# Moving half of a depthwise convolution, and one column pair's decays and scaled products, to GpSimd

**Profile.** One profiled execution on the slowest core, in us unless ns is written; L12 is line 12 of the kernel. 1 busy time (PEld: TensorE's weight loads), 2 busy tenths in 40 slices (PEclk: granted clock), 3 DMA queues, 4 the chain that ended last, 5 costly groups with the idle time before them and its releaser, 6 DMA issues.

```text
span 281.9 us, 5406 instructions; the slowest of 8 cores (278.1 to 281.9 us)
## 1 busy us (share of the span) xinstructions
PE 246.9 (88%) x2164; PEld 165.1 (59%) x2164; DVE 104.8 (37%) x318; ACT 81.6 (29%) x223; POOL 31.0 (11%) x99
## 2 busy tenths in 40 slices
PE   0389999997799989889799989998799999999992
PEld 0368555554455555555466555555455689999740
DVE  0613121431142224224122434321133368859752
ACT  1104121222013112212211112123202246776552
POOL 7200000000000000000000001300000096000000
PEclk9999999999799999999999999999979999999998
DMA  6999999999999999999999999999999960000004
GB/s 129 313 322 332 297 345 328 328 346 329 336 341 328 343 334 331 336 346 338 325 336 342 331 344 335 335 336 341 334 315 329 263 204 7 2 2 1 2 0 150
DMA packets 12857, 75.67 MB, mean 268 GB/s; under 512 B 1696, under 2 KB 2080, under 8 KB 4896
## 3 DMA queue, kind: packets, MB, share of 16 engines
q1 hardware_dynamic: 12832, 75.32, 80.9%
HBM read 74.27 MB, written 1.05 MB: 267 GB/s over the span
## 4 chain that ended last, share of the span: by engine, by line
DMA 51%; PE 42%; ACT 2%; DVE 1%; issue 1%; SPq 1%; ACTq 0%
DMA K<-ctx 48%; PE CT_PS L1071 16%; DMA X<-x 3%; PE S_PS L1299 2%; PE CT_PS L1193 2%; PE S_PS L1093 2%; PE CTX_PS L1132 1%; PE GEN_PS L1299 1%; PE GEN_PS L1154 1%; ACT XN L1019 1%; PE C_PS L1098 1%; PE PT_PS L1106 1%; PE CTX_PS L1335 1%; PE S_PS L1200 1%; PE S_PS L1064 1%
## 5 line engine op out<-in xcount | busy, mean ns | idle before, releaser
L1071 PE MATMUL CT_PS<-K,WKV 128*64 128x256 f32 x1024 | 126.9, 391 | 16.4 <-DMA K<-ctx 15.8
L1071 PEld LDWEIGHTS CT_PS<-K,WKV 128*64 128x64 f32 x1024 | 73.6, 139 | 51.8 <-issue 13.4
L493 DVE TENSOR_REDUCE NEGMAX<-S_PS 128x1 f32<-128x257 f32 x32 | 13.5, 421 | 95.5 <-PE S_PS L1093 95.5
L877 ACT ACTIVATE PR<-S_PS,NEGMAX 128x257 f32<-128x257 f32 x32 | 15.3, 477 | 102.6 <-DVE NEGMAX L493 102.6
L870 ACT COPY CT<-CT_PS 128x256 f32<-128x256 f32 x32 | 12.0, 374 | 51.7 <-PE CT_PS L1071 51.7
L414 POOL COPY PL<-PR 128x1 f32<-128x1 f32 x32 | 5.9, 186 | 185.5 <-DVE PR L503 185.5
L1093 PE MATMUL S_PS<-CT,QB 128*128 128x257 f32 x64 | 21.7, 421 | 0.1
L1093 PEld LDWEIGHTS S_PS<-CT,QB 128*128 128x128 f32 x64 | 9.6, 190 | 9.8 <-issue 9.4
L509 DVE TENSOR_TENSOR PD<-PT_PS,CONSTS 32x512 f32<-32x512 f32 x7 | 4.8, 679 | 27.4 <-PE PT_PS L1113 27.4
L1132 PE MATMUL CTX_PS<-PT,C 128*64 128x64 f32 x256 | 14.5, 234 | 0.0
L1106 PE MATMUL PT_PS<-CONSTS,PR 128*128 128x128 f32 x64 | 14.0, 300 | 0.1
(11 more groups left out here) (269 smaller groups left out, 283.0 us busy)
## 6 DMA issues: line engine op xcount, KB each, us to landing
K<-ctx SPq DMA_DIRECT2D x62, 1024.0 KB, 26.7
K<-ctx SPq DMA_DIRECT2D x4, 512.0 KB, 26.8
X<-x SPq DMA_DIRECT2D x2, 512.0 KB, 6.7
out<-XN SPq DMA_DIRECT2D x4, 256.0 KB, 2.3
WA<-wa SPq DMA_DIRECT2D x1, 784.0 KB, 27.6
TAPB<-taps SPq DMA_DIRECT2D x1, 616.0 KB, 20.3
WQ<-wq SPq DMA_DIRECT2D x1, 512.0 KB, 8.7
WQK<-wqk SPq DMA_DIRECT2D x1, 512.0 KB, 9.9
```

What stands on the lines that cost most here:

```text
L493: V.reduce_max(NEGMAX[:, i % 2:i % 2 + 1], S_PS[i % 2][:, 0:NKV], AX.X, negate=True).then_inc(max_made, 1)
L877: A.activation(PR[:, i % 2, :], S_PS[i % 2][:, 0:NKV], ACT.Exp, bias=NEGMAX[:, one], scale=1.0, accum_out=SUMS[:, one]).then_inc(exp_made, 1)
L1071: last = mm(CT_PS[i % 2][c * LKV:(c + 1) * LKV, 0:KMAIN], WKV[:, e, :], K[:, i % SLOTS, e, c, :], start=e == 0, stop=e == EC - 1)
```

**Timings so far.**

| what | us |
|---|---|
| kernel time, median of 2 runs | 284.02 |
| the profiled execution: its own time | 283.68 |
| its span, slowest core (all 8: 278.1 to 281.9) | 281.9 |
| layer 0, first dt matmul to first dt matmul of layer 1 | 235.90 to 252.17 |
| filter of the second channels, pair 1, layer 0 and layer 1 (14 matmuls each) | 241.81 and 258.08 |
| busy in 236 to 240: PE, DVE, ACT, POOL | 4.00, 3.63, 3.89, 1.61 |
| busy in 240 to 244: PE, DVE, ACT, POOL | 4.00, 3.56, 2.13, 0.00 |
| busy in 244 to 248: PE, DVE, ACT, POOL | 4.00, 2.80, 3.96, 0.00 |

**Task.**

```python
x = x + attention(layernorm(x), ctx)         # 64 steps x 32 columns x 1024
h = gelu(layernorm(x) @ w_down.T + b_down)   # 1024 -> 128
h = hydra(h); h = hydra(h)                   # two layers, below
x = x + mix_and_up(h)
x = x + experts(layernorm(x))

def hydra(u):                                # u: columns x 64 steps x 128
    z, xBC, dt2 = split(u @ in_w.T)          # z: 256, xBC: 256 + 32, dt2: 2 x 4 heads
    dt_fw, dt_bw = softplus(dt2 + dt_bias)
    xBC = silu(causal_conv(xBC, conv_w, conv_b))   # depthwise, 7 taps along the 64 steps
    xs, B, C = split(xBC)                    # 256, 16, 16 channels
    # a scan forward and one backward with decay exp(dt * -exp(A_log)), input dt * x * B, output by C
    y = scan_fw(xs, dt_fw, B, C) + scan_bw(xs, dt_bw, B, C)
    y = y + xs * (xs @ fcD_w.T + D)
    yz = y * silu(z)
    return (yz * rsqrt(mean(yz ** 2) + 1e-5) * norm_w) @ out_w.T
```

**Change tried.** TensorE projects the second channels of pair 1 without taps (`X1_PS[1]`), ScalarE copies them into a row padded with zeros (`X1P`), and GpSimd filters them: one product of 7 windows of 128 elements with their taps, and three additions of 384, 256 and 128 elements a partition. GpSimd then makes pair 1's decays, scaled products and their sum, which VectorE made. GpSimd's sums for the bias row, which stood ahead of layer 0, come after its layer 0 work. On VectorE `skip_factors(y, 0)` moves up before `scaled_products(y, 0)`. On ScalarE the silu of the first channels now precedes both silus of the second.

```diff
+            pool.memset(X1P[:, :], 0.0)
...
-            pool.wait_ge(mid_w_loaded, 48)
-            pool.wait_ge(wn_made, 1)
-            products = WSUM[:, :, :].rearrange("p e n -> p (e n)")[:, 0:EC * NOUT].rearrange("p (e n) -> p e n", n=NOUT)
-            pool.tensor_tensor(products, WN[:, :, :], BUPC[:, :].unsqueeze(2).broadcast_to([P, EC, NOUT]), ALU.mult).then_inc(wsum_step, 1)
-            n = EC // 2
-            for step in range(1, WSUM_STEPS + 1):
-                pool.wait_ge(wsum_step, WSUM_STEPS + step)
-                pool.tensor_tensor(products[:, 0:n, :], products[:, 0:n, :], products[:, n:2 * n, :], ALU.add).then_inc(wsum_step, 1)
-                n //= 2
+            def bias_row():
...
+                pool.wait_ge(down_kept, 2)
...
+            def second_conv(y):
+
+                pool.wait_ge(x1_kept, y + 1)
+                if y == 0:
+                    pool.wait_ge(ct_filled, PAIRS)
+                step = CONV1_STEPS * y
+                padded = X1P[:, :]
+                windows = bass.AP(padded.tensor, padded.offset, [list(padded.ap[0]), [1, TAPS], [L + TAPS - 1, GB], [1, L]])
+                pool.tensor_tensor(TERMS.rearrange("p k (b l) -> p k b l", l=L), windows,
+                                   small("conv1").unsqueeze(2).unsqueeze(3).broadcast_to([P, TAPS, GB, L]), ALU.mult).then_inc(conv1_step, 1)
+                pool.wait_ge(conv1_step, step + 1)
+                pool.tensor_tensor(TERMS[:, 0:3, :], TERMS[:, 0:3, :], TERMS[:, 3:6, :], ALU.add).then_inc(conv1_step, 1)
+                pool.wait_ge(conv1_step, step + 2)
+                pool.tensor_tensor(TERMS[:, 0:2, :], TERMS[:, 0:2, :], TERMS[:, 2:7:4, :], ALU.add).then_inc(conv1_step, 1)
+                pool.wait_ge(conv1_step, step + 3)
+                pool.tensor_tensor(TERMS[:, 0, :], TERMS[:, 0, :], TERMS[:, 1, :], ALU.add).then_inc(conv1_step, 1)
+
+            for y in range(LAYERS):
+                second_conv(y)
+                g = GROUPS - 1
+                pool.wait_ge(ad_made, y + 1)
+                pool.tensor_tensor(DEC[:, g, :, :, :], *decays_and_reach(g), ALU.mult).then_inc(dec_made[g], 1)
+                pool.wait_ge(gm_made, y + 1)
+                pool.tensor_tensor(GH[:, g, :, :, :], *sizes_and_products(g), ALU.mult).then_inc(gh_made[g], 1)
+                pool.wait_ge(gh_made[g], y + 1)
+                pool.tensor_tensor(GH[:, g, 0, :, :], GH[:, g, 0, :, :], GH[:, g, 1, :, :], ALU.add).then_inc(gs_step[g], 1)
+                if y == 0:
+                    bias_row()
...
-                for g in range(GROUPS):
-                    decays(y, g)
+                decays(y, 0)
                 reaching_products(y)
+                skip_factors(y, 0)
                 scaled_products(y, 0)
                 both_ways(y, 0)
-                skip_factors(y, 0)
                 skip_diagonals(y, 0)
-                scaled_products(y, 1)
-                both_ways(y, 1)
                 skip_factors(y, 1)
...
+                act.wait_ge(x1_projected, y + 1)
+                A.copy(X1P[:, :].rearrange("p (b l) -> p b l", b=GB)[:, :, TAPS - 1:], by_step(X1_PS[1][:, 0:GT])).then_inc(x1_kept, 1)
                 act.wait_ge(sp_step, SP_STEPS * y + 2)
...
-                second_part(0)
                 act.wait_ge(conv_step, TAPS * (y + 1))
                 A.activation(XS[:, 0, :], CONV[:, :], ACT.Silu).then_inc(xs_made, 1)
-                second_part(1)
+                act.wait_ge(x1_filled, y + 1)
+                A.activation(XS[:, 1, tokens(0)], X1_PS[0][:, 0:GT], ACT.Silu, bias=small("cbias", 1)).then_inc(x1_made, 1)
+                act.wait_ge(conv1_step, CONV1_STEPS * (y + 1))
+                A.activation(XS[:, 1, tokens(1)], TERMS[:, 0, :], ACT.Silu, bias=small("cbias", 1)).then_inc(x1_made, 1)
                 A.preload_act_table_set(LN_EXP)
...
+                mm(X1_PS[1][:, 0:GT], INW[:, DIN + P:2 * DIN], U[:, y, of(1), :].rearrange("p b l -> p (b l)"), start=True, stop=True).then_inc(x1_projected, 1)
...
-                for g in range(GROUPS):
-                    if g == 1:
-                        products(y)
-                    filtered([X1_PS[g][:, 0:GT]], 0, P, y, [g]).then_inc(x1_filled[g], 1)
+                filtered([X1_PS[0][:, 0:GT]], 0, P, y, [0]).then_inc(x1_filled, 1)
+                products(y)
```

More of the change, by code:

```diff
@@ L51 @@
 SP_STEPS = 8
+CONV1_STEPS = 4
 NE, R = 4, 16
@@ L72 @@
 CONST = {"ident": P, "segf": P, "segb": P, "reach": WAYS * L, "own": L, "tri": NE * NE}
-SMALL = {"conv0": TAPS, "cbias": FT + 1, "drow": NH, "fcd": FT * NH, "normw": FT, "bdown": 1, "dtb": NH, "alog": NH, "gate": 1}
+SMALL = {"conv0": TAPS, "conv1": TAPS, "cbias": FT + 1, "drow": NH, "fcd": FT * NH, "normw": FT, "bdown": 1, "dtb": NH, "alog": NH, "gate": 1}
 def spans(widths):
@@ L149, in program @@
         SHIFTS, DIAG = sb("SHIFTS", [P, 2]), sb("DIAG", [P, P])
+        X1P = sb("X1P", [P, GB * (L + TAPS - 1)])
         U = sb("U", [P, LAYERS + 1, NB, L])
@@ L171, in program @@
         CONV, XS, SZ, DEC, GH, RS = carve((PAIRS - 4) % SLOTS, [(TOK,), (FT, TOK), (FT, TOK), (GROUPS, WAYS, NH, L), (GROUPS, WAYS, NH, L), (GROUPS, GT)])
-        W, DG, GM, XT, YZ, SQ = carve((PAIRS - 3) % SLOTS, [
-            (GROUPS, NH, L), (GROUPS, NH, L), (GROUPS, WAYS, L), (GROUPS, DIN), (GROUPS, FT, GT), (GROUPS, FT, GT)])
+        W, DG, GM, XT, YZ, SQ, TERMS = carve((PAIRS - 3) % SLOTS, [
+            (GROUPS, NH, L), (GROUPS, NH, L), (GROUPS, WAYS, L), (GROUPS, DIN), (GROUPS, FT, GT), (GROUPS, FT, GT), (TAPS, GT)])
         FREE_SLOT = PAIRS % SLOTS
@@ L251, in program @@
         sp_step, sp_exp, sp_ln, ad_made, dec_made = sem("sp_step"), sem("sp_exp"), sem("sp_ln"), sem("ad_made"), sems("dec_made")
+        x1_projected, x1_kept, conv1_step = sem("x1_projected"), sem("x1_kept"), sem("conv1_step")
         conv_step, bc_made, x1_made, xs_made, z_made = sem("conv_step"), sem("bc_made"), sem("x1_made"), sem("xs_made"), sem("z_made")
-        gs_step, gh_made, x1_filled, xt_filled, seg_filled = sems("gs_step"), sems("gh_made"), sems("x1_filled"), sems("xt_filled"), sems("seg_filled")
-        gm_filled, gm_made, gd_made, dg_made = sem("gm_filled"), sem("gm_made"), sems("gd_made"), sems("dg_made")
+        gs_step, gh_made, xt_filled, seg_filled = sems("gs_step"), sems("gh_made"), sems("xt_filled"), sems("seg_filled")
+        x1_filled = sem("x1_filled")
+        gm_filled, gm_made, gd_made, dg_made = sem("gm_filled"), sem("gm_made"), sem("gd_made"), sem("dg_made")
         xt_made, seg_exp, w_made = sems("xt_made"), sems("seg_exp"), sems("w_made")
@@ L430, in _ @@
             shifts(1)
-            pool.wait_ge(mid_w_loaded, 48)
-            pool.wait_ge(wn_made, 1)
-            products = WSUM[:, :, :].rearrange("p e n -> p (e n)")[:, 0:EC * NOUT].rearrange("p (e n) -> p e n", n=NOUT)
-            pool.tensor_tensor(products, WN[:, :, :], BUPC[:, :].unsqueeze(2).broadcast_to([P, EC, NOUT]), ALU.mult).then_inc(wsum_step, 1)
-            n = EC // 2
-            for step in range(1, WSUM_STEPS + 1):
-                pool.wait_ge(wsum_step, WSUM_STEPS + step)
-                pool.tensor_tensor(products[:, 0:n, :], products[:, 0:n, :], products[:, n:2 * n, :], ALU.add).then_inc(wsum_step, 1)
-                n //= 2
+            def bias_row():
+                pool.wait_ge(mid_w_loaded, 48)
+                pool.wait_ge(wn_made, 1)
+                pool.wait_ge(down_kept, 2)
+                products = WSUM[:, :, :].rearrange("p e n -> p (e n)")[:, 0:EC * NOUT].rearrange("p (e n) -> p e n", n=NOUT)
+                pool.tensor_tensor(products, WN[:, :, :], BUPC[:, :].unsqueeze(2).broadcast_to([P, EC, NOUT]), ALU.mult).then_inc(wsum_step, 1)
+                n = EC // 2
+                for step in range(1, WSUM_STEPS + 1):
+                    pool.wait_ge(wsum_step, WSUM_STEPS + step)
+                    pool.tensor_tensor(products[:, 0:n, :], products[:, 0:n, :], products[:, n:2 * n, :], ALU.add).then_inc(wsum_step, 1)
+                    n //= 2
@@ L688, in skip_factors @@
                 dve.wait_ge(xt_filled[g], y + 1)
-                V.tensor_tensor(GD[:, g, :], XT_PS[g][:, P:P + NH], small("drow"), ALU.add).then_inc(gd_made[g], 1)
+                V.tensor_tensor(GD[:, g, :], XT_PS[g][:, P:P + NH], small("drow"), ALU.add).then_inc(gd_made, 1)
             def skip_diagonals(y, g):
-                dve.wait_ge(gd_made[g], y + 1)
+                dve.wait_ge(gd_made, GROUPS * y + g + 1)
                 V.tensor_tensor(DG[:, g, :, :], GD[:, g, :].unsqueeze(2).broadcast_to([P, NH, L]),
-                                OWN.unsqueeze(1).broadcast_to([P, NH, L]), ALU.mult).then_inc(dg_made[g], 1)
+                                OWN.unsqueeze(1).broadcast_to([P, NH, L]), ALU.mult).then_inc(dg_made, 1)
             def scaled_products(y, g):
@@ L965, in _ @@
                 A.activation(SZ[:, :, :].rearrange("p k n -> p (k n)"), Z_PS[:, :], ACT.Silu).then_inc(z_made, 1)
-                def second_part(g):
```

(14 more changed lines are left out.)

**Effect.** Change in run time: +0.98%.

The changed kernel took 286.26 us (median of 24 runs) against 283.43 us for the kernel before (23 runs): a ratio of 1.0098, 95% interval 1.0077 to 1.0119. It is slower by about 2.8 us, and it lies outside the predicted range of 281.8 to 285.8 us.

What follows compares the result with a forecast made beforehand. TensorE was taken to bound both scan layers. A gain of 2.2 us there and a loss of 1.8 us at layer 0's bias row gave -0.4 us, so 283.6 us, range 281.8 to 285.8.

Steps and rivals of the forecast that it cites:

- a gain of 2.2 us on TensorE: Both scan layers: pair 1's filter leaves TensorE, estimated to gain 1.1 us per layer, 2.2 in all.
- a loss of 1.8 us at the bias row: Layer 0: TensorE waits in order for the bias row's sums, losing about 1.8 us and ending 0.7 late.
- TensorE bounds both layers: Both scan layers: TensorE always busy; 14 matmuls of about 1.8 us go, a projection of about 0.3 us comes.
- The turn then waits for ScalarE's silus: Turn to time: waits for ScalarE, whose silus come some 0.4 us later because of the new copy; gain 1.1 us per layer.
- GpSimd's speed: GpSimd's chain: products 2.0 to 2.3 ns an element, additions 2.7 to 5.2; filter 1.9 + 2.9 us with its gaps.
- The bias row's sums come late: Layer 0: sums of 3.7 us, now after GpSimd's chain, end near 249.8; TensorE wants them at about 248.0.
- the strongest way to the other side: Both layers: VectorE and GpSimd slow each other, chain 2.5 us longer each, pair 1's work and bias row late; 286.5 us.

**Why the prediction was wrong.**

It forecast 283.6 us, a change of -0.4 us, from a gain of 2.2 us on TensorE and a loss of 1.8 us at the bias row; measured was +2.8 us (286.26 against 283.43 us, ratio 1.0098).

The main cause: GpSimd's wide filter instructions held VectorE's small softplus steps, which stand between the taps of the other half of the filter. In layer 0 of the changed kernel a step on 16 elements took 1.40 us, until GpSimd's 896-element product ended. With GpSimd's filter cut to 4 of the 64 time steps the same softplus step took 0.17 us, the turn to time came 6.27 us after the layer's first product in place of 8.13, and the kernel took 0.9946 of the kernel before. With all the work left in and only the taps moved ahead of the softplus steps that had stood between them, the turn came after 6.28 us and the kernel took 1.0022.

The Trainium skill states the rule behind it on the page "SBUF — State Buffer", section "Who interferes with whom": VectorE's second pair of SBUF ports is GpSimd's only one, and where a VectorE instruction has two SBUF inputs and GpSimd's reads SBUF, or where VectorE uses both of its pairs for one tensor, the second to issue is blocked until the first has ended. The trace agrees: two steps with two SBUF inputs (0.77 and 0.45 us, for 0.17 each with the narrow filter) end 0.03 us after GpSimd's instructions, and the taps, with one operand in PSUM, kept their 0.46 us. The longest hold, of 1.40 us, is on a step with a single SBUF input, and no row shows whether it used both pairs.

Step by step:

- TensorE bounds both layers, and the change takes some 1.5 us a layer from it. Right up to the turn: with GpSimd's filter nearly gone, and the wait with it, the turn came 1.3 us earlier than in the kernel before (6.27 against 7.57 us after the layer's first product).
- The turn then waits for ScalarE's silus, which come 0.4 us later, and 1.1 us a layer is gained. This is the step that failed. It took VectorE's taps to end when they had ended before, since none was changed. They ended 7.28 us after the layer's first product in place of 5.04, and TensorE waited 1.9 us. The turn came 0.56 us later than before instead of 1.1 earlier in layer 0 (0.44 later in layer 1). A gain of 2.2 us became a loss of 1.0. ScalarE's new order has a small part in it: the silu that the turn waits for now stands behind that of the first channels, and ended 0.25 us after it (243.95 against 243.70). No run puts that order back.
- GpSimd's speed: the filter was priced at 4.8 us. Its four instructions took 1.69, 1.00, 0.73 and 0.46, and it was done 4.1 us after it began. The side that was watched, GpSimd, ran better than priced; the other side of the collision paid.
- The bias row's sums come late, TensorE waits, and layer 0 loses 1.8 us. Wrong mechanism: they ended at 250.30 and TensorE came for them at 251.39. They cost by holding VectorE (a product on 256 elements took 0.92 us for 0.41). With these sums moved ahead of the filter again, the stretch from the turn to layer 1 fell from 9.72 to 9.08 us and layer 0 from 17.85 to 16.52 and 16.82 us on the two cores without a drop of the clock. On the other six layer 0 took 18.5 to 19.7 us: there the filter or the sums held other steps, and the whole stayed at 1.0085.
- Not foreseen at all: TensorE's wait of 1.8 to 1.9 us before the turn brought a drop of its granted clock, to the lower of its two levels, on six of eight cores. With the wait filled by products whose results are not used, there was no drop on any core, and the layers took 17.85 and 17.13 us on all, against up to 18.5 and 18.3 in the changed kernel.
- The sentence on the strongest way to the other side had VectorE and GpSimd slowing each other all along, for 286.5 us. That they collide was right; that the time came out near it was luck, since it put the cost on GpSimd's chain (2.5 us longer a layer), on pair 1's decays and on the bias row coming late. GpSimd's filter ran in 4.1 us, shorter than priced, and the cost lay in VectorE's taps. The collision was put down as a tail, though the kernel before had shown it: GpSimd's additions on 483 elements took 2.52 us beside VectorE, those on 588 took 1.69 with VectorE nearly idle, and beside the last of the former the 16-element step that later took 1.40 us took 0.28 and ended 0.02 us after GpSimd.

The sum closes, for the cores without a drop of the clock, from lengths of stages (from a layer's first product to its turn to time, and from there to the layer's end): +0.56 and +0.44 us up to the turns in the two layers, +1.02 (9.72 less 8.70) and +0.44 (9.13 less 8.69) after them, 2.5 us in all; the drop adds 0.6 us or more on the others, and the slowest core sets the time. Of the 1.02 us some 0.6 are the bias row. About 0.2 in each layer are pair 1's decays and products: with them back on VectorE and the bias row ahead, the stretches after the turns took 8.87 and 8.92 us, where the bias row ahead alone had left 9.08 and 9.12. What makes up the last 0.2 us a layer was not isolated.

**What to carry to other kernels.**

Before moving work to GpSimd, list what VectorE runs in the same microseconds. A VectorE instruction whose inputs all lie in SBUF can be held to the end of a wide GpSimd instruction, however small it is (1.40 us for 16 elements), and all that stands behind it in VectorE's order comes later with it. Those with an input from PSUM kept their 0.46 us here. Moving such PSUM-reading instructions ahead of the held ones brought the kernel from 1.0098 to 1.0022 (0.9987 to 1.0058) of the kernel before. Where TensorE is full, an added wait of under 2 us can cost 0.6 to 1.1 us beyond its own length, by the granted clock after it.

**What the hardware showed beyond what was expected.**

- A hold is not proportional. 16 elements took 1.40 us beside an 896-element product and 0.17 us beside one cut to 56 elements, and a RECIPROCAL on the same 16 elements, with a single input, took 0.23 us right beside GpSimd's 256-element addition, as it did with the narrow filter (0.24).
- It goes both ways: where the starts lie clearly apart, the later one is held. In the kernel before, GpSimd's product of 552 elements started 0.60 us ahead of VectorE's 1024-element addition; the product took 1.11 us and the addition 1.59. With the taps first and the bias row ahead, on core 1, it started 0.05 us behind that addition; the product took 2.14 us and the addition 1.23.
- Hundredths of a microsecond decide who is held. With only the bias row moved ahead, the filter's product starts 0.02 or 0.03 us before the same 16-element step on five cores; on four of them the step took 1.70 or 1.71 us, on the fifth 0.17.
- The same wait of 1.8 to 1.9 us of TensorE brought a drop of the granted clock in layer 0 on five of eight cores and in layer 1 on two. Every core had the wait in both layers; what decides between them was not found.
